# A post-norm attention layer with a token-mix feed-forward on 8 cores: loads, opening products and the hand-over between the two halves re-ordered

## The chip, the cores and the metric

The kernel runs on the 8 cores of one Trainium2 chip. Each core takes two of the 16 sequences and works alone; nothing is exchanged. The time of a run is that of the slowest core, in microseconds (us) on the device. A profile is one execution, recorded on its slowest core, here core 3.

TensorE (PE) multiplies, VectorE (DVE) and ScalarE (ACT) work on elements and read and write the matmul banks (PSUM), GpSimd (POOL) works on elements in SBUF only, and SyncE (SP) issues every DMA from one queue, in program order. Each engine takes its instructions in the order in which they are written and stops at the first whose semaphore is not there yet.

## The reference

```python
# x: (16, 1024, 512), 16 heads of 32, float32
qkv = x @ Wqkv.T + bqkv;  q, k, v = split(qkv)
q, k = rope(rmsnorm(q, gq)), rope(rmsnorm(k, gk))
qf, kf = relu(q), relu(k)                        # per head
vk  = einsum('bhlp,bhld->bhpd', [v, 1], kf)      # linear attention: sums over the sequence
res = einsum('bhpd,bhld->bhlp', vk, qf)
attn = res[..., :-1] / (res[..., -1:] + 1e-6)
x = layernorm(x + rmsnorm(attn @ Wout.T + bout, gout))
# feed-forward with token mix
x_prev = x shifted by one token (zero at the start of a sequence)
xr = mu_r * x + (1 - mu_r) * x_prev;   xk = mu_k * x + (1 - mu_k) * x_prev
out = sigmoid(xr @ W_r.T) * (relu(xk @ W_k.T) ** 2 @ W_v.T)
x = layernorm(x + out)
```

## The kernel before

A core has 2048 tokens: 16 tiles of 128, eight tiles to a sequence (`TB` = 8). Every large product is made three times over, high by high, high by low and low by high part, in four chunks of the 512 inputs: 12 matmuls of 128x512, lines 389 to 392. The high part is a copy by ACT (`x_high`, `w_high`), the low part a subtraction by DVE (`x_low`, `w_low`).

The program is a list of slots. In slots 0 to 15 the core makes key, query and value of tile s (`k_product`, `q_product`, `v_product`). A bias is written into the bank ahead of each product by ACT (`k_bias`, `q_bias`, `v_bias`), DVE multiplies by the norm's gain and by cosine and sine (`k_gain`, `k_parts`, `q_gain`, `q_parts`), POOL adds the two parts (`k_rotate`, `q_rotate`) and makes the inverse root mean squares (`qk_rms`), ACT makes the key features and takes the values (`k_features`, `v_take`), and `kv_product` adds the tile to the sums of its sequence.

At the end of a sequence the sums are folded with the output weights: ACT takes them out (`take_kv`), PE transposes them (`fold_transposes`), spreads the key sums over the partitions (`sums_diag` ahead of `sums_broadcast`), and `fold_product` multiplies by `Wout`. After that, tile n = s - 9 goes through `q_denominator`, `q_scale`, `q_transposes`, `q_high`, `q_low` and `o_product`, and tile m = s - 10 through norm, residual and layer norm to `y_write`. `y_transpose` and two DMAs (`y_leave`, `y_return`) turn each finished tile, so that tokens lie along the free dimension in `yT`.

From slot 16 (`MIX_START`) blocks of two tiles go through the feed-forward while the second sequence's attention outputs are still being made: `before_part` (ACT: (1 - mu) times the earlier token), `mixed` (DVE: plus mu times the token), high and low parts, `key_product`, `receptance_product`, `value_product`. The first block meets the fold of the second sequence, which needs the sums of tile 15.

The order around the change is written out by hand in five lists, one for each engine. In slot 15 of the list of PE stands k, q, `q_transposes(6)`, `kv_product(14)`, v, `o_product(6)`; in slot 16:

```python
q_transposes(n)              # n = 7
kv_product(TILES - 1)
o_product(n)
fold_transposes(1); sums_broadcast(1); fold_product(1)
for i in range(PAIRS): key_product(0, i)
```

## Time and profile before

| | us |
|---|---|
| median of 3 runs (lowest, highest) | 377.22 (376.41, 378.45) |
| the profiled execution, its own time | 376.0 |
| its span, first to last instruction, on the slowest core | 374.2 |
| PE busy | 347.8 (93%) |
| DVE, ACT, POOL busy | 269.1, 227.8, 191.6 |

The profiled execution lies 1.8 us above its span and 1.2 us below the median of the runs. In the rows further down, a row of the order of work gives start, duration, engine, line, operation, what it writes and reads, the shape and how many were merged; the bracket is the idle time just before it and what ended it.

### The profile page before, as it was taken

The page shows a single profiled execution, that of the slowest core. Times are in us where ns is not written, and L with a number is a line of the kernel's source. Part 1 is how long each engine was busy: PE and PEld are TensorE (multiplying, and loading weights), DVE is VectorE, ACT ScalarE, POOL GpSimd, SP SyncE. Part 2 cuts the span into 40 slices and gives each one's busy share as a digit, 9 for nine tenths or more (in the row PEclk, how much of TensorE's full clock was granted, in tenths as well). Part 3 has the DMA queues.
Part 4 walks back from the last instruction along what each step waited for, and adds up shares of the span by engine and source line. Part 5 has one row for each costly group of instructions (what it writes and reads, how often), then busy time and mean ns, then how long its engine had stood idle before and what let it go on. Part 6 is the DMA issues. An engine that isn't in the chain of part 4 may idle for free.

```text
span 374.2 us, 6445 instructions; the slowest of 8 cores (372.4 to 374.2 us)
## 1 busy us (share of the span) xinstructions
PE 347.8 (93%) x2159; PEld 282.0 (75%) x2159; DVE 269.1 (72%) x458; ACT 227.8 (61%) x463; POOL 191.6 (51%) x293
## 2 busy tenths in 40 slices
PE   4998999999999999999699999898998998899993
PEld 3676788887688888888568896785876987797973
DVE  2487666545779788987498987987897849673844
ACT  4576655556666566653779475485565677576651
POOL 1026655442336567655834286385474585616253
PEclk9999999999999999999989999999999999999998
DMA  7986110101101221145360152342332434241011
GB/s 192 309 282 173 30 29 30 31 28 56 58 1 58 59 84 30 44 145 98 118 133 2 28 109 64 77 105 70 71 98 59 84 88 96 74 99 43 30 56 56
DMA packets 54945, 30.83 MB, mean 82 GB/s; under 512 B 35584, under 2 KB 44416, under 8 KB 54912
## 3 DMA queue, kind: packets, MB, share of 16 engines
q1 hardware_dynamic: 54912, 30.42, 29.9%
q8 instruction: 17, 0.28, 0.3%
q14 instruction: 16, 0.13, 0.2%
HBM read 22.02 MB, written 8.39 MB: 81 GB/s over the span
## 4 chain that ended last, share of the span: by engine, by line
PE 41%; DVE 21%; issue 16%; POOL 13%; ACT 8%; DVEq 0%; POOLq 0%; ACTq 0%
DVE area L1011 4%; PE psum_k L389 4%; PE psum_k L392 4%; PE psum_k L391 4%; PE psum_v L389 4%; PE psum_q L389 3%; PE psum_q L392 3%; PE psum_q L391 3%; PE psum_v L391 3%; PE psum_v L392 3%; POOL inv_std L1222 3%; DVE stats L990 3%; DVE q_prod L954 2%; POOL area L1244 2%; PE psum_o L389 2%
## 5 line engine op out<-in xcount | busy, mean ns | idle before, releaser
L1179 POOL TENSOR_TENSOR area<-area 128x256 f32<-128x256 f32 x32 | 23.0, 739 | 55.7 <-DVE area L916 55.7
L1219 POOL TENSOR_SCALAR var_eps<-mean_var 128x1 f32<-128x1 f32 x32 | 9.9, 310 | 69.2 <-DVE mean_var L992 66.8
L389 PE MATMUL psum_q<-wa_hi,key_hi 128*128 128x256 f32 x128 | 37.0, 289 | 1.0 <-DVE wa_lo L1019 1.0
L389 PE MATMUL psum_v<-wa_hi,area_r 128*128 128x512 f32 (+1 forms) x92 | 36.9, 401 | 0.0
L391 PE MATMUL psum_q<-wa_lo,key_hi 128*128 128x256 f32 x128 | 36.2, 283 | 0.0
L392 PE MATMUL psum_q<-wa_hi,key_lo 128*128 128x256 f32 x128 | 36.2, 283 | 0.0
L391 PE MATMUL psum_v<-wa_lo,area_r 128*128 128x512 f32 (+1 forms) x92 | 35.5, 386 | 0.0
L392 PE MATMUL psum_v<-wa_hi,area_r 128*128 128x512 f32 (+1 forms) x92 | 35.4, 385 | 0.0
L1011 DVE SCALAR_TENSOR_TENSOR area<-area,mu 128x256 f32<-128x256 f32 x64 | 30.6, 533 | 4.4 <-ACT area L713 4.4
L745 ACT ACTIVATE y<-h_sum,shift,inv_std 128x512 f32<-128x512 f32 x16 | 13.1, 819 | 31.7 <-POOL shift L1227 31.7
L725 ACT ACTIVATE wa_hi<-area 128x512 fp32r<-128x512 f32 x32 | 19.6, 627 | 19.6 <-DVE area L1011 19.6
L389 PE MATMUL psum_o<-fold_hi,qT_hi 128*128 128x512 f32 x64 | 25.8, 403 | 6.0 <-ACT psum_o L606 6.0
L389 PE MATMUL psum_k<-wa_hi,area_r 128*128 128x512 f32 x64 | 26.5, 414 | 5.1 <-DVE wa_lo L886 3.7
L1244 POOL TENSOR_TENSOR area<-area,y 128x512 f32<-128x512 f32 x15 | 22.8, 1517 | 14.3 <-DVE area L1031 14.3
L1214 POOL TENSOR_TENSOR h_sum<-h_sum,x_res 128x512 f32<-128x512 f32 x16 | 22.0, 1376 | 14.3 <-DVE h_sum L985 14.3
L1179 POOL TENSOR_TENSOR q_ring<-area 128x256 f32<-128x256 f32 x32 | 24.5, 786 | 9.3 <-DVE area L916 9.3
L389 PE MATMUL psum_k<-wa_hi 128*128 128x512 f32 x64 | 25.6, 400 | 3.3 <-POOL wa_lo L1255 3.3
L713 ACT ACTIVATE area<-area,mu_rest 128x256 f32<-128x256 f32 x64 | 27.9, 499 | 0.0
L985 DVE SCALAR_TENSOR_TENSOR h_sum<-psum_o,rms,gain_o 128x512 f32<-128x512 f32 x16 | 12.0, 751 | 20.3 <-POOL rms L1208 20.3
L389 PE MATMUL psum_q<-wa_hi,area_r 128*128 128x512 f32 x64 | 25.8, 403 | 0.7 <-DVE wa_lo L886 0.7
L1024 DVE TENSOR_TENSOR area_r<-area,area_r 128x512 fp32r<-128x512 f32 x16 | 17.2, 1076 | 12.7 <-ACT area L736 12.7
L389 PEld LDWEIGHTS psum_q<-wa_hi,key_hi 128*128 128x128 f32 x128 | 24.5, 191 | 1.7 <-issue 1.6
(171 smaller groups left out, 1082.5 us busy)
## 6 DMA issues: line engine op xcount, KB each, us to landing
area<-x_T SPq DMA_DIRECT2D x16, 256.0 KB, 2.8
x_res<-x SPq DMA_DIRECT2D x16, 256.0 KB, 2.8
y_mid<-y_blocks SPq DMA_DIRECT2D x64, 64.0 KB
area<-y_mid SPq DMA_DIRECT2D x64, 64.0 KB, 2.8
out<-area SPq DMA_DIRECT2D x15, 256.0 KB, 2.1
y<-w_kqv SPq DMA_DIRECT2D x8, 256.0 KB, 7.2
y<-w_ffn SPq DMA_DIRECT2D x6, 256.0 KB, 8.8
q_ring<-w_kqv SPq DMA_DIRECT2D x4, 256.0 KB, 9.6
```

What stands on the lines that cost most here:

```text
L389: nc.tensor.matmul(psum, lhs_hi(c), rhs_hi(c), start=(c == 0 and not onto), stop=False, skip_group_check=onto)
L391: nc.tensor.matmul(psum, lhs_hi(c), rhs_lo(c), start=False, stop=False, skip_group_check=onto)
L392: last = nc.tensor.matmul(psum, lhs_lo(c), rhs_hi(c), start=False, stop=(c == KC - 1), skip_group_check=onto)
L713: nc.scalar.activation((mix_k, mix_r)[i // KC][:, c], yT[:, b % 2, c, 0:BLK], ACT.Copy, scale=mu_rest[:, 1 - i // KC, c:c + 1]).then_inc(a ...
L725: nc.scalar.activation(hi[:, c:c + 2], mix[:, c:c + 2], ACT.Copy).then_inc(a_m, 1)
L745: nc.scalar.activation(dst, src, ACT.Identity, bias=shift[:, place, n:n + 1], scale=inv_std[:, place, n:n + 1]).then_inc(done, 1)
L985: nc.vector.scalar_tensor_tensor(out=h_sum[:, n % 2, :], in0=psum_o[:, :], scalar=rms[:, n, SO:SO + 1], in1=gain_o[:, :], op0=ALU.mult, op ...
L1011: nc.vector.scalar_tensor_tensor(out=mix, in0=yT[:, b % 2, c, 1:BLK + 1], scalar=mu[:, 1 - i // KC, c:c + 1], in1=mix, op0=ALU.mult, op1=A ...
L1024: nc.vector.tensor_tensor(uT_lo[:, 2 * i:2 * i + 2], act_u[:, i], f32(uT_hi[:, 2 * i:2 * i + 2]), ALU.subtract).then_inc(d_ul, 1)
L1179: last = nc.gpsimd.tensor_tensor(parts[0][:, :, side], parts[1][:, :, side], parts[2][:, :, 1 - side], ALU.add)
L1214: nc.gpsimd.tensor_tensor(h_sum[:, n % 2, :], h_sum[:, n % 2, :], x_res[:, n % 2, :], ALU.add) \
L1244: nc.gpsimd.tensor_tensor(z[:, t % 2, :], z[:, t % 2, :], y[:, t % Y_RING, :], ALU.add).then_inc(p_z, 1)
```

## The change

It does the following, in the order of the program.

- SP loads one row of the key bias (2 KB) first, then tile 0, the key weights, tile 1, the query weights with the query bias behind their first chunk, the value weights, and only then the other biases, gains and rotation tables; the whole key bias comes behind tile 2.
- PE opens with four products of ones, puts the key bias of tiles 0 and 1 into their banks by a product of one row of ones with the loaded row (`bias_begins`), with four more products of ones behind the first of the two. ACT's `k_bias(0)` and `k_bias(1)` go away, and ACT takes tile 1 and the squares of key 0 ahead of the query weights.
- `sums_diag` moves from DVE to ACT. In slot 9 `fold_transposes(0)` and `sums_broadcast(0)` stand behind `k_product(9)`, and `fold_product(0)` behind `q_product(9)`.
- In slot 15 PE has the order key, value, query, `kv_product(15)`, `o_product(6)`; the inverse root mean square of the last key is made by itself (`last_k_rms`). In slot 16 the fold stands ahead of `o_product(7)`.
- The mix of block 0 is made in two parts: POOL makes `diff` = token minus earlier token (`first_difference`), DVE makes `mu * diff + earlier token`. ACT's eight `before_part` of block 0 go away.
- The receptance weights are loaded behind the first `y_return`s, and the value weights of the feed-forward right behind them; the low parts of the receptance weights move from POOL to DVE, two chunks in slot 15 and two in slot 16. Inside `area` the pieces are laid out anew.

```diff
+            sp.dma_start(bias_row, b_kqv[0:1, WK]).then_inc(row_in, 16)
             load_x(0)
-            load_bias(WK)
             load_w(WK)
             load_x(1)
+            load_w(WQ, [0])
             load_bias(WQ)
+            load_w(WQ, [1, 2, 3])
+            load_w(WV)
             load_bias(WV)
             load_gain(WK)
...
-            load_w(WQ)
+            load_x(2)
+            load_bias(WK)
             load_gain(WQ)
-            load_w(WV)
-            load_x(2)
...
+            def bias_begins(psum):
+                nc.tensor.matmul(psum[:, :], ones[0:1, :], bias_row, start=True, stop=False, skip_group_check=True)
...
-            for psum in (*psum_k, *psum_q, psum_o, psum_v, psum_t):
+            for psum in (*psum_q, psum_o, psum_v):
                 last = nc.tensor.matmul(psum[:, :], ones_r[:, 0:P], ones_r[:, :], start=True, stop=True)
             last.then_inc(t_begun, 1)
 
+            pe.wait_ge(row_in, 16)
+            bias_begins(psum_k[0])
+            for _ in range(4):
+                nc.tensor.matmul(psum_t[:, :], ones_r[:, 0:P], ones_r[:, :], start=True, stop=True)
...
+                elif s == TB + 1:
+
                     fold_transposes(0)
                     sums_broadcast(0)
+                    q_product(s)
+                    fold_product(0)
+                    kv_product(s - 1)
+                    q_transposes(n)
+                    v_product(s)
+                    o_product(n)
...
+                else:
+
+                    q_transposes(n)
+                    kv_product(s - 1)
+                    v_product(s)
+                    q_product(s)
+                    kv_product(s)
+                    o_product(n)
...
                 if s == MIX_START:
                     q_transposes(n)
-                    kv_product(TILES - 1)
-                    o_product(n)
                     fold_transposes(1)
                     sums_broadcast(1)
                     fold_product(1)
+                    o_product(n)
...
+                if b == 0:
+                    dve.wait_ge(p_d, c // 2 + 1)
...
+                    y_part, rest = diff[:, c], yT[:, 0, c, 0:BLK]
...
+            def first_difference(i):
+                c = slice(2 * i, 2 * i + 2)
+                pool.wait_ge(y_back[0], Y_BACK)
...
+                nc.gpsimd.tensor_tensor(diff[:, c], yT[:, 0, c, 1:BLK + 1], yT[:, 0, c, 0:BLK], ALU.subtract) \
+                    .then_inc(p_d, 1)
```

Three places of the order, before and now. The first is PE's beginning, up to the first chunk of key product 0. `ones_r` is a block of ones, `area` as the first input is the loaded bias row, `wa_hi` and `wa_lo` are the weights' high and low parts. Before:

```order
L521 MATMUL psum_k<-ones_r 128x512 x2
L521 MATMUL psum_q<-ones_r 128x512 x2
L521 MATMUL psum_o<-ones_r 128x512
L521 MATMUL psum_v<-ones_r 128x512
L521 MATMUL psum_t<-ones_r 128x512
L389 MATMUL psum_k<-wa_hi,area_r 128x512
```

Now:

```order
L532 MATMUL psum_q<-ones_r 128x512 x2
L532 MATMUL psum_o<-ones_r 128x512
L532 MATMUL psum_v<-ones_r 128x512
L388 MATMUL psum_k<-area,ones 128x512
L538 MATMUL psum_t<-ones_r 128x512 x4
L396 MATMUL psum_k<-wa_hi,area_r 128x512
L398 MATMUL psum_k<-wa_lo,area_r 128x512
L399 MATMUL psum_k<-wa_hi,area_r 128x512
L388 MATMUL psum_k<-area,ones 128x512
L396 MATMUL psum_k<-wa_hi,area_r 128x512
```

Seven products of ones become eight with a bias product among them, and a second bias product stands behind the first chunk. The second place is SP's queue at the same time; `x_T` are tiles, `w_kqv` weights in chunks of 256 KB, `b_kqv` and `g_kq` biases and gains. Before:

```order
L283 DMA area<-x_T 128x512
L291 DMA area<-b_kqv 128x512
L287 DMA y<-w_kqv 128x512 x4
L283 DMA area<-x_T 128x512
L291 DMA area<-b_kqv 128x512 x2
L294 DMA area<-g_kq 128x512
L328 DMA area<-rope_cos 128x128
L329 DMA area<-rope_sin 128x256
L287 DMA y<-w_kqv 128x512 x4
L294 DMA area<-g_kq 128x512
L287 DMA q_ring<-w_kqv 128x512 x4
```

Now:

```order
L326 DMA area<-b_kqv 1x512
L289 DMA area<-x_T 128x512
L293 DMA y<-w_kqv 128x512 x4
L289 DMA area<-x_T 128x512
L293 DMA y<-w_kqv 128x512
L297 DMA area<-b_kqv 128x512
L293 DMA y<-w_kqv 128x512 x3
L293 DMA q_ring<-w_kqv 128x512 x4
L297 DMA area<-b_kqv 128x512
L300 DMA area<-g_kq 128x512
L336 DMA area<-rope_cos 128x128
L337 DMA area<-rope_sin 128x256
```

The last chunk of the value weights is preceded by 14 pieces of 256 KB instead of nearly 19. The third place is ACT from the squares of key 15 to the sums of the second sequence; `rms` marks `k_features`, `mu_rest` marks `before_part`, `kv_diag` and `kv_sums` are `take_kv`. Before:

```order
L606 ACTIVATE psum_o<-bias_o 128x512
L602 ACTIVATE squares,sum_sq<-psum_q 128x512
L697 ACTIVATE qT_hi<-psum_t 128x512
L745 ACTIVATE y<-h_sum,shift,inv_std 128x512
L598 ACTIVATE wa_hi<-y 128x512 x2
L598 ACTIVATE wa_hi<-q_ring 128x512 x2
L644 ACTIVATE area<-psum_v 128x16x32
L668 ACTIVATE area<-area,rms 128x512
L602 ACTIVATE squares,sum_sq<-psum_o 128x512
L697 ACTIVATE qT_hi<-psum_t 128x512
L606 ACTIVATE psum_o<-bias_o 128x512
L677 ACTIVATE kv_diag<-psum_kv 32x4x32 x4
```

Now:

```order
L636 ACTIVATE psum_o<-bias_o 128x512
L739 ACTIVATE qT_hi<-psum_t 128x512
L628 ACTIVATE wa_hi<-y 128x512 x2
L675 ACTIVATE area<-psum_v 128x16x32
L702 ACTIVATE area<-area,rms 128x512
L785 ACTIVATE y<-h_sum,shift,inv_std 128x512
L632 ACTIVATE squares,sum_sq<-psum_q 128x512
L711 ACTIVATE kv_diag<-psum_kv 32x4x32 x4
L712 ACTIVATE kv_sums<-psum_kv 128x4
L719 ACTIVATE k_diag<-ident,kv_sums 128x128 x4
```

Value and key features of tile 15 come ahead of the squares of its query, and the sums are taken out ahead of everything that belongs to `o_product(7)`.

## Rows read from the trace of the kernel before

**Rows 1.** The page: the span.

```profile
span 374.2 us, 6445 instructions; the slowest of 8 cores (372.4 to 374.2 us)
```

**Rows 2.** The order of work in the opening, core 3, PE.

```profile
1.36 1.22 PE L521 MATMUL psum_k<-ones_r 128*128 128x512 f32 x2 [1.36 <-POOL ones_r L1259]
...
4.08 0.63 PE L521 MATMUL psum_t<-ones_r 128*128 128x512 f32 x1
...
8.43 0.77 PE L389 MATMUL psum_k<-wa_hi,area_r 128*128 128x512 f32 x1 [3.72 <-DVE wa_lo L886]
...
12.39 0.39 PE L389 MATMUL psum_k<-wa_hi,area_r 128*128 128x512 f32 x1
...
30.02 0.47 PE L389 MATMUL psum_k<-wa_hi,area_r 128*128 128x512 f32 x1 [1.30 <-ACT psum_k L606]
```

**Rows 3.** The same stretch, ACT taking weights.

```profile
6.93 0.63 ACT L594 ACTIVATE wa_hi<-y 128x512 fp32r<-128x512 f32 x1 [1.06 <-DMA y<-w_kqv]
...
7.91 0.63 ACT L594 ACTIVATE wa_hi<-y 128x512 fp32r<-128x512 f32 x1 [0.35 <-DMA y<-w_kqv]
...
15.22 0.64 ACT L594 ACTIVATE wa_hi<-y 128x512 fp32r<-128x512 f32 x1 [2.69 <-DMA y<-w_kqv]
```

**Rows 4.** The order of work in the opening, core 1, PE.

```profile
8.21 0.76 PE L389 MATMUL psum_k<-wa_hi,area_r 128*128 128x512 f32 x1 [3.65 <-DVE wa_lo L886]
...
10.91 0.47 PE L389 MATMUL psum_k<-wa_hi,area_r 128*128 128x512 f32 x1
```

**Rows 5.** The same on core 5.

```profile
7.97 0.77 PE L389 MATMUL psum_k<-wa_hi,area_r 128*128 128x512 f32 x1 [3.25 <-DVE wa_lo L886]
...
13.59 0.58 PE L389 MATMUL psum_k<-wa_hi,area_r 128*128 128x512 f32 x1
```

**Rows 6.** The order of work around the first fold, core 3, PE.

```profile
93.60 1.12 PE L446 MATMUL psum_q<-k_diag,ones 128*128 128x512 f32 x2 [0.80 <-DVE area L916]
...
94.16 0.79 PE L389 MATMUL psum_k<-wa_hi,area_r 128*128 128x512 f32 x1
...
107.25 0.39 PE L389 MATMUL psum_o<-fold_hi,qT_hi 128*128 128x512 f32 x1
```

**Rows 7.** The order of work from key product 15 to the first block, core 3, PE.

```profile
169.66 0.39 PE L389 MATMUL psum_k<-wa_hi,area_r 128*128 128x512 f32 x1
...
178.87 0.39 PE L389 MATMUL psum_o<-fold_hi,qT_hi 128*128 128x512 f32 x1
...
181.60 0.60 PE L470 MATMUL psum_t<-ident,q_scaled 128*128 128x128 f32 x4
...
185.42 0.47 PE L389 MATMUL psum_o<-fold_hi,qT_hi 128*128 128x512 f32 x1 [2.81 <-ACT psum_o L606]
...
189.79 0.64 PE L436 MATMUL psum_k<-ident,kv_diag 128*128 128x128 f32 x4
...
194.31 0.68 PE L389 MATMUL psum_q<-wa_hi,key_hi 128*128 128x256 f32 x1
```

**Rows 8.** The same stretch: ACT, POOL, and the line of `sums_diag` (ns min/median/max).

```profile
184.67 0.60 ACT L606 ACTIVATE psum_o<-bias_o 128x512 f32<-128x512 f32 x1 [1.52 <-DVE h_sum L985]
...
187.21 2.52 POOL L1248 TENSOR_TENSOR wa_lo<-q_ring,wa_hi 128x512 fp32r<-128x512 f32 x2
...
L937 DVE TENSOR_SCALAR k_diag<-ident,kv_sums x8: 275/282/1320, 91.5 to 189.7; 128x128 f32<-128x128 f32 x8
```

**Rows 9.** SP's issues in slot 15, and one row of DMA issues (us to landing).

```profile
164.01 0.81 SPq L356 DMA_DIRECT2D y<-w_ffn  x2
...
170.55 5.35 SPq L318 DMA_DIRECT2D area<-y_mid  x8
...
q_ring<-w_ffn SPq DMA_DIRECT2D x2, 256.0 KB, 4.5
```

**Rows 10.** The order of work ahead of the second block, ACT.

```profile
204.73 1.70 ACT L713 ACTIVATE area<-area,mu_rest 128x256 f32<-128x256 f32 x4
...
211.95 0.63 ACT L725 ACTIVATE wa_hi<-area 128x512 fp32r<-128x512 f32 x1 [4.65 <-DVE area L1011]
```

More of the change, by code:

```diff
@@ L283, in load_x, with load_w @@
                 sp.dma_start(xT_in[:, s % 2], x_T[s]).then_inc(x_loaded[s % 2], 16)
-            def load_w(w):
-                for c in range(KC):
+            def load_w(w, chunks=range(KC)):
+                for c in chunks:
                     sp.dma_start(w_stage[w][c], w_kqv[c * P:(c + 1) * P, w * D:(w + 1) * D]) \
@@ L352, in _ @@
                     sp.dma_start(x_res[:, n % 2, :], x[n * P:(n + 1) * P, :]).then_inc(res_loaded[n % 2], 16)
+                if s == MIX_START - 1:
+                    for t in range(BT):
+                        y_return(t)
                 if s == TILES - 1:
@@ L363, in _ @@
                     y_leave(s - Y_LAG)
-                if s == MIX_START - 1:
-                    for t in range(BT):
-                        y_return(t)
                 b, second = mix_slot(s)
@@ L560, in _ @@
                     fold_product(1)
+                    o_product(n)
                     for i in range(PAIRS):
@@ L589, in x_high, with w_high @@
                 nc.scalar.activation(xT_hi[:, s % 2], xT_in[:, s % 2], ACT.Copy).then_inc(a_x, 1)
-            def w_high(w):
-                for c in range(KC):
+            def w_high(w, chunks=range(KC)):
+                for c in chunks:
                     act.wait_ge(w_in[w][c], 16)
@@ L678, in take_kv, with sums_diag @@
                 nc.scalar.activation(kv_sums[:, seq, :], kv_cols[:, :, DH], ACT.Copy).then_inc(a_kd, 1)
+            def sums_diag(seq):
+                act.wait_ge(a_kd, seq + 1)
+                act.wait_ge(out_in, 4 * 16)
+                need(act, t_ks, seq)
+                for c in range(KC):
+                    last = nc.scalar.activation(k_diag[:, c], ident[:, :], ACT.Copy, scale=kv_sums[:, seq, c:c + 1])
+                last.then_inc(a_dg, 1)
             def take_transposes(seq):
@@ L788, in _ @@
                     k_squares(s)
+                if s == LAST:
+                    o_bias(n)
+                    q_high(n)
+                    for c in (0, 1):
+                        mix_w_high(rec_hi, rec_stage, rec_in, a_rec, c)
+                    v_take(s)
+                    k_features(s)
+                    y_write(m)
+                    q_squares(s)
+                    take_kv(1)
+                    sums_diag(1)
+                    break
                 if s == TB + 1:
+                    take_transposes(0)
+                    take_sums(0)
+                    q_squares(s)
                     for c in range(KC):
                         fold_high(0, c)
-                if s + 1 < TILES:
+                if s > 1:
                     k_bias(s + 1)
@@ L795, in _ @@
                     o_bias(n)
[L796 removed]
+                if s >= 2 and s != TB + 1:
                     q_squares(s)
@@ L821, in _ @@
                     q_high(n)
-                    o_bias(n)
-                    take_kv(1)
-                    for i in range(KC):
-                        before_part(0, i)
                     take_transposes(1)
@@ L828, in _ @@
                     take_sums(1)
+                    o_bias(n)
                     mixed_high(0, 1)
-                    for i in range(KC, 2 * KC):
-                        before_part(0, i)
+                    for c in (2, 3):
+                        mix_w_high(rec_hi, rec_stage, rec_in, a_rec, c)
+                    mixed_high(0, 2)
+                    mixed_high(0, 3)
                     o_squares(n)
@@ L930, in k_parts @@
                 times_cos_sin(k_cos[:, :], k_sin[:, :], psum_k[s % 2][:, :], s, d_kp)
-            def sums_diag(seq):
-                dve.wait_ge(a_kd, seq + 1)
-                dve.wait_ge(out_in, 4 * 16)
-                need(dve, t_ks, seq)
-                for c in range(KC):
-                    last = nc.vector.tensor_scalar(k_diag[:, c], ident[:, :], kv_sums[:, seq, c:c + 1], None, ALU.mult)
-                last.then_inc(d_dg, 1)
             def fold_low(seq):
@@ L1104, in _ @@
                 if s == MIX_START:
-                    o_norm(m)
-                    q_low(n)
-                    y_transpose(s - Y_LAG)
-                    sums_diag(1)
                     for i in range(KC):
                         mixed(0, i)
-                    for i in range(PAIRS):
-                        mixed_low(0, i)
+                    q_low(n)
+                    o_norm(m)
+                    mixed_low(0, 0)
+                    mixed_low(0, 1)
                     for i in range(KC, 2 * KC):
@@ L1115, in _ @@
                     h_stats(m)
+                    for c in (2, 3):
+                        mix_w_low(rec_hi, rec_lo, rec_stage, a_rec, d_rec, c)
+                    y_transpose(s - Y_LAG)
                     fold_low(1)
```

181 lines of the change are left out of this document (103 added, 78 removed).

## The prediction

> **What bounds the kernel now.** I read the page first: PE is busy 93% of a span of 374.2 us [rows 1], so only time in which PE stands still, or runs at half its rate, can be won. Then the list of who waited for whom on PE, and the order of work in the three stretches where it names waits of any size. The reader should look at the start of one matmul and that of the next: a 128x512 matmul follows its predecessor after 0.43 us where the clock is at its lower level (1.2 GHz) and after 0.23 us at the upper one (2.4 GHz), so that a product of 12 takes 5.1 or 2.73 us.
>
> There are three such stretches. In the opening PE makes seven products of ones from 1.36 on, stands idle for 3.72 us until the first key weights are there, starts key product 0 at 8.43 and goes at the low clock until 12.39; key product 2 starts only at 30.02, 1.30 us after PE was ready, because ACT's bias for it came late [rows 2]. Around the first fold PE waits 0.80 us for a bank [rows 6]. Around the second, PE waits 2.81 us ahead of `o_product(7)`, for a bias that ACT could write only when DVE had emptied the bank [rows 7, 8], and then that product takes 4.37 us (185.42 to 189.79) where `o_product(6)` took 2.73 (178.87 to 181.60): the clock went down behind the idle time [rows 7]. Between and behind these, PE is paced by its own work or by a loop of the other engines that the edits leave alone, so that what is won in one of the three reaches the end whole.
>
> **The opening.** Weights reach ACT at the pace of the loads: the first chunk of the key weights is the third piece of 256 KB to land, at 6.93, the next follows 0.98 us later [rows 3]. The whole key bias ahead of it becomes a row of 2 KB, so the first chunk should land at 6.93 - 0.98 = 5.95. From landing to product it took 8.43 - 6.93 = 1.50 us [rows 2, 3]; key product 0 starts at 7.45. The query weights, for which ACT waited 2.69 us and until 15.22 [rows 3], land behind six pieces instead of over ten, and stop being a wait. So from the end of key product 0 to key product 2 there are five products of 2.73 us in a row, 13.7 us. Key product 2's bias now stands ahead of the key features on ACT; it needs the key gain and the tables (16 to 17 pieces, landing near 21.4 at 0.98 us each), about 2.0 us of DVE and 0.6 of ACT, so 24.0, which is earlier than PE gets there.
>
> What is unknown is when key product 0 ends. No row of before shows the clock behind such an opening, so I bound it. With the clock up all through, the product is paced by its chunks: the fourth lands at 5.95 + 3 x 0.98 = 8.9 and is multiplied from 10.4 on for 0.7 us: end at 11.1, key product 2 at 24.8, 5.2 us earlier than 30.02. With the clock down: on the eight cores it rose between 2.7 us (core 1, 8.21 to 10.91 [rows 4]) and just over 5.6 us (core 5, 7.97 to 13.59 or little later [rows 5]) after key product 0 began. With core 5's 5.6 to 6.0 us from 7.45, three chunks go at 1.28 us, the bias product of one row among them costs at most twice the 1.12 us of the float32 product in [rows 6], and the last chunk goes fast: end at 14.1, key product 2 at 27.8, 2.2 us earlier. The eight cores differ, and the slowest of them is the time. The engine now works almost without a gap from 1.5 to 7 us, longer than core 1 took to rise [rows 4] and about as long as core 5 [rows 5]. I take the middle, **3.7 us**, with both ends kept.
>
> The extra products of ones and the bias products cost nothing, because they lie in the time in which PE waits for weights (3.72 us [rows 2]) or for the second chunk, 0.98 us behind the first [rows 3]; without that cover they would cost 1.1 us each for the two bias products.
>
> **The first fold.** The 0.80 us [rows 6] go, since by the end of key product 9 the bank is long empty, and one change from float32 products back to the others falls away, whose first matmul takes 0.79 us instead of 0.4. Against this stands that `fold_product(0)` now ends closer to `o_product(0)` by one product, 2.73 us: ACT must copy four folds, write a bias and take the query's high part, and DVE follow, before that product begins. Stepping through these I get a new wait of about 0.5. Bounds: a gain of 1.2, or a loss of 0.3 if that chain is a microsecond longer. I take a gain of **0.6**.
>
> **The second fold.** T is the start of key product 15 (169.66). Before, 24.65 us lie between T and the first product of the first block (194.31), of which 2.81 are idle and 4.37 - 2.73 = 1.64 are low clock [rows 7]. The work in it is the same in the new order, 20.2 us. Where it could wait in the new order, by the durations of before: `kv_product(15)` is due at T + 9.2; its value is taken at T + 7.2 and its key features are ready at T + 8.0, 1.2 us ahead. The sums come out of the bank and are spread by ACT until T + 12.3; PE comes to them at T + 13.4. `fold_product(1)` wants the transposes that ACT copies behind the squares of `o_product(6)` and `q_high(7)`, at T + 14.5, and PE is there at T + 14.2: a wait of 0.3. `o_product(7)` is due at T + 17.6 and its bias written at T + 16.3. The first block's two-part mix on DVE and ACT is done at T + 17.8; PE comes at T + 20.5. So 24.65 becomes 20.5, no idle time is long enough to compare with the 2.81 us that took the clock down, and the gain is **4.1**; bounds 3.0 (next part) and 4.4.
>
> DMAs: before, the four receptance chunks were issued from 164.01 on, T - 5.7, and the eight `y_return` of 5.35 us behind them [rows 9]. Now the eight stand in front. Issued at the latest from T - 5.7 on, they end at T - 0.3, the four at T + 1.4, and with 4.5 us to landing [rows 9] the chunks are there at T + 5.9; as `y_return` no longer stands behind a wait for DVE, probably at T + 3.6. ACT wants them at T + 4.7, and has the 1.2 us of `kv_product(15)` besides. `y_return` of block 1 moves back, since `y_transpose(4)` now comes late in slot 16 on DVE: its data land some 12.5 us behind the first block's start instead of within 3. ACT wants them 10.4 us behind it (204.73 - 194.31), waits 2.1, and has 4.65 us of idle time directly behind [rows 10], so that nobody else waits.
>
> ACT loses the eight `before_part` of block 0 (3.4 us, twice the 1.70 of [rows 10]), which cost only where they delay the fold; that is in the 4.1. POOL gains two differences of about 1.3 us and loses four subtractions of that size (2.52 for two [rows 8]); both beside PE.
>
> A price from the row of `sums_diag`: one of its four operations takes 0.28 us, but up to 1.32 while POOL's subtractions ran [rows 8]. Moved to ACT they are clear of that. But DVE's subtractions for the receptance weights now run beside POOL's differences. If each waits out the other, q gain and parts, the mix and `o_norm(6)` come 2.5 us later, and the bias of `o_product(7)` at T + 18.7 instead of T + 16.3: 1.1 us of the 4.1 go. That is the lower bound above. The Trainium skill ("SBUF — State Buffer", Who interferes with whom) says that a VectorE instruction with two SBUF inputs and a GpSimd instruction that reads SBUF exclude each other for their whole length. By that rule the sum would be that of rival B below; the row shows it for `sums_diag`, not for a subtraction of two SBUF inputs.
>
> **The sum.** 3.7 + 0.6 + 4.1 = 8.4 us. The profiled execution would go from 376.0 to 367.6, its span from 374.2 to 365.8; the median of the runs lay 1.2 us above the profiled one, so **368.8 us**.
>
> **The rivals.** *A, the new opening carries the clock on every core* before key product 0 begins: 5.2 instead of 3.7, so 367.3. For it: core 1 rose 2.7 us after its product began [rows 4], and the products of ones now span about 5.5 us; against it: core 5 [rows 5]. The Trainium skill ("TensorE: Matmul & The Clock Gate", What's actually happening) says that the clock is throttled by default and released by activity, at a point that shifts from run to run; by that rule A is what the products of ones do. *B, POOL and DVE in each other's way* at the second fold: 1.1 less, 369.9. *C, the opening wins only its load order*, the clock stays down on the slowest core: 2.2 instead of 3.7, 370.3. *D, slower:* the receptance chunks come late behind the `y_return`s. ACT's wait for them stands ahead of the value and key features of tile 15, and all that follows on PE waits with it. Each microsecond behind T + 5.9 costs one; landing at T + 14.3 eats the whole gain, from T + 16.2 on the kernel is slower by over 0.5% (above 379.1 us), also because the idle time would take the clock down as before. Against it: 10 us for which no row shows a cause.
>
> **How the numbers follow.** Forecast 0.42, A 0.25, B 0.12, C 0.11, D 0.10, of which 0.06 within 0.5% of 377.22 and 0.04 above. About 0.5% is what a measurement of this kernel can tell from no change. Faster by more than that: 0.90. The range: all gains at their upper ends, 5.2 + 1.2 + 4.4 = 10.8, give 366.4, and the runs spread 0.8 us below their median, 365.6; the lower ends, 2.2 - 0.3 + 3.0 = 4.9, give 372.3, and with 1.2 us of spread above, 373.5. That leaves out D and little more.
>
> **What would show it.** In the changed profile: key weights' first chunk at ACT near 6.0; key product 0 at 7.5 and ending between 11.1 and 14.1; key product 2 between 24.8 and 27.8 without a wait ahead of it; no 0.80 us behind the first transposes; from key product 15 to the first block 20.5 us, with no matmul at 0.43 us between; and from there to the last instruction 179.9 us as before (374.2 - 194.31 [rows 1, 7]). The prediction is wrong if that last stretch changes, if `kv_product(15)` waits, or if key product 2 waits for its bias.

## The result, and the profile after

The changed kernel takes 373.46 us (median of 4 runs, 373.27 to 374.32) where the kernel before took 377.13 beside it: a ratio of 0.9902, interval 0.9876 to 0.9929, or 3.7 us less. A second set on another chip gave 0.9877 (0.9847 to 0.9907). Forecast were 8.4 us less; the time lies at the upper edge of the forecast's range.

The page after, first line; it answers to [rows 1]:

```profile
span 371.5 us, 6449 instructions; the slowest of 8 cores (367.6 to 371.5 us)
```

The eight spans lay within 1.8 us of each other before; now they lie 3.9 us apart. The spread arises in the opening. On the slowest core, core 1, PE's order of work there (start, duration, engine, line, operation), which answers to [rows 2]:

```profile
3.50 2.07 PE L388 MATMUL psum_k<-area,ones 1*128 1x512 f32 x2
5.50 2.08 PE L538 MATMUL psum_t<-ones_r 128*128 128x512 f32 x4
7.38 0.63 PE L396 MATMUL psum_k<-wa_hi,area_r 128*128 128x512 f32 x1
...
8.79 2.07 PE L388 MATMUL psum_k<-area,ones 1*128 1x512 f32 x2
...
16.50 0.57 PE L398 MATMUL psum_k<-wa_lo,area_r 128*128 128x512 f32 x1
16.91 0.40 PE L399 MATMUL psum_k<-wa_hi,area_r 128*128 128x512 f32 x1
...
30.76 0.43 PE L396 MATMUL psum_k<-wa_hi,area_r 128*128 128x512 f32 x1
```

Nothing waits here, and key product 0 starts at 7.38 (forecast 7.45). But the matmuls follow each other at 0.43 us, the lower level (1.2 GHz), all through key product 0 and well into key product 1, until 16.9. Key product 2 starts at 30.76, later than before (30.02). The same on core 2, the fastest:

```profile
8.72 1.12 PE L388 MATMUL psum_k<-area,ones 1*128 1x512 f32 x2
...
10.11 0.40 PE L398 MATMUL psum_k<-wa_lo,area_r 128*128 128x512 f32 x1
...
26.62 0.43 PE L396 MATMUL psum_k<-wa_hi,area_r 128*128 128x512 f32 x1
```

There the upper level comes at 8.7, and key product 2 at 26.62. In the second set another core was slowest; which one is late changes from run to run.

Key product 0 starts at 7.38 on all eight cores, and it isn't the loads that set this. On core 1 ACT had the first chunk at 5.03, and DVE's low part of it was done at 6.39:

```profile
5.70 0.69 DVE L931 TENSOR_TENSOR wa_lo<-y,wa_hi 128x512 fp32r<-128x512 f32 x1 [0.38 <-ACT wa_hi L624]
```

PE was still with its own opening products then.

In both excerpts the last row lasts 0.43, not 0.39: the granted clock is 0.81 there. By stretches, core 1 of the changed kernel; columns are the stretch, its length, busy time of PE, PEld, DVE, ACT and POOL, the granted clock (on this core it reads 1.00 from 12 to 16 us too, where the pitch is that of 1.2 GHz, so that level is read from the pitch), DMA share, GB/s:

```profile
20.00:24.00 4.00, 4.00 (x18) 3.32 (x17) 3.80 (x7) 3.25 (x8) 0.01 (x1) 0.85 1.00 281
...
32.00:36.00 4.00, 4.00 (x46) 3.07 (x46) 3.93 (x7) 1.90 (x4) 3.42 (x7) 0.81 0.70 240
36.00:40.00 4.00, 4.00 (x20) 3.27 (x18) 2.62 (x6) 3.44 (x8) 1.88 (x3) 1.00 0.22 68
```

The first profile of the kernel before has 1.00 in all these stretches. Whether this stage came with the change is one of the questions below.

The first fold after, which answers to [rows 6]: the 0.80 us ahead of the sums are gone, and `o_product(0)` waits only 0.15.

```profile
96.66 1.02 PE L457 MATMUL psum_q<-k_diag,ones 128*128 128x512 f32 x2
97.11 0.79 PE L396 MATMUL psum_q<-wa_hi,area_r 128*128 128x512 f32 x1
...
107.76 0.50 PE L396 MATMUL psum_o<-fold_hi,qT_hi 128*128 128x512 f32 x1 [0.15 <-DVE qT_lo L1016]
```

The second fold, core 1, PE, which answers to [rows 7]. T is 170.59, the start of key product 15.

```profile
170.59 0.39 PE L396 MATMUL psum_k<-wa_hi,area_r 128*128 128x512 f32 x1
...
179.89 0.46 PE L435 MATMUL psum_kv<-area 128*32 128x33 f32 x32
...
183.58 0.60 PE L447 MATMUL psum_k<-ident,kv_diag 128*128 128x128 f32 x4
184.31 1.10 PE L457 MATMUL psum_k<-k_diag,ones 128*128 128x512 f32 x2
185.85 1.10 PE L472 MATMUL psum_k<-wo,kvT 128*128 128x512 f32 x2 [0.45 <-ACT kvT L725]
...
188.96 0.79 PE L396 MATMUL psum_o<-fold_hi,qT_hi 128*128 128x512 f32 x1
189.59 0.39 PE L398 MATMUL psum_o<-fold_lo,qT_hi 128*128 128x512 f32 x1
...
192.13 0.28 PE L396 MATMUL psum_q<-wa_hi,key_hi 128*128 128x256 f32 x1
192.24 0.28 PE L398 MATMUL psum_q<-wa_lo,key_hi 128*128 128x256 f32 x1
```

The 2.81 us of waiting and the slow `o_product(7)` are gone; T to the first block takes 21.54 instead of 24.65 (forecast 20.5). Left are the 0.45 for the transposes and 0.26 ahead of the sums (183.58 to 184.31, where four such transposes took 0.47 before, 189.79 to 190.26). ACT in the same stretch, which answers to [rows 8]:

```profile
176.13 1.16 ACT L628 ACTIVATE wa_hi<-y 128x512 fp32r<-128x512 f32 x2 [0.92 <-DMA q_ring<-w_ffn]
...
180.27 0.82 ACT L785 ACTIVATE y<-h_sum,shift,inv_std 128x512 f32<-128x512 f32 x1 [1.36 <-POOL shift L1300]
180.99 0.58 ACT L632 ACTIVATE squares<-psum_q 128x512 f32<-128x512 f32 x1
```

Two waits stand out: 0.92 us for the receptance chunks, at T + 5.5, and 1.36 us for POOL ahead of `y_write(5)`, behind which the squares of query 15 and the taking of the sums are queued. From the first block to the end it is 371.5 - 192.13 = 179.4 us (before 179.9).

### The profile page after: what moved, and what is told of

Read it like the earlier page. It is cut to its first block, busy times and chain, and to the rows that moved or that the text cites. A ratio compares the mean times of both kernels' runs of the same rounds, so it can differ in the third digit from the quotient of the medians.

```text
span 371.5 us, 6449 instructions; the slowest of 8 cores (367.6 to 371.5 us)
## 1 busy us (share of the span) xinstructions
PE 353.5 (95%) x2164; PEld 285.0 (77%) x2164; DVE 268.8 (72%) x454; ACT 226.8 (61%) x461; POOL 191.6 (52%) x293
## 4 chain that ended last, share of the span: by engine, by line
PE 50%; DVE 20%; POOL 12%; issue 10%; ACT 7%; DVEq 0%; ACTq 0%; POOLq 0%
PE psum_k L396 5%; PE psum_k L398 5%; PE psum_k L399 5%; DVE area L1059 4%; PE psum_v L396 4%; PE psum_q L396 4%; PE psum_q L399 4%; PE psum_q L398 4%; PE psum_v L398 3%; PE psum_v L399 3%; POOL inv_std L1295 3%; DVE q_prod L991 2%; DVE stats L1027 2%; PE psum_o L396 2%; PE psum_o L399 2%
## 5 line engine op out<-in xcount | busy, mean ns | idle before, releaser
L1235 POOL TENSOR_TENSOR area<-area 128x256 f32<-128x256 f32 x32 | 24.1, 774 | 53.0 <-DVE area L961 53.0
L1292 POOL TENSOR_SCALAR var_eps<-mean_var 128x1 f32<-128x1 f32 x32 | 10.7, 336 | 62.4 <-DVE mean_var L1029 59.9
L765 ACT ACTIVATE wa_hi<-area 128x512 fp32r<-128x512 f32 x32 | 19.7, 626 | 20.5 <-DVE area L1059 20.5
L1287 POOL TENSOR_TENSOR h_sum<-h_sum,x_res 128x512 f32<-128x512 f32 x16 | 22.5, 1404 | 14.3 <-DVE h_sum L1022 14.3
L940 DVE TENSOR_TENSOR area_r<-area,area_r 128x512 fp32r<-128x512 f32 x16 | 12.2, 764 | 22.1 <-ACT area_r L619 22.1
L396 PE MATMUL psum_k<-wa_hi,area_r 128*128 128x512 f32 x64 | 26.8, 419 | 0.0
L398 PE MATMUL psum_k<-wa_lo,area_r 128*128 128x512 f32 x64 | 26.4, 413 | 0.0
L399 PE MATMUL psum_k<-wa_hi,area_r 128*128 128x512 f32 x64 | 26.3, 411 | 0.0
L1071 DVE TENSOR_TENSOR area_r<-area,area_r 128x512 fp32r<-128x512 f32 x16 | 17.1, 1070 | 12.3 <-ACT area L776 12.3
```

Source lines behind the costliest of these rows:

```text
L396: nc.tensor.matmul(psum, lhs_hi(c), rhs_hi(c), start=(c == 0 and not onto), stop=False, skip_group_check=onto)
L398: nc.tensor.matmul(psum, lhs_hi(c), rhs_lo(c), start=False, stop=False, skip_group_check=onto)
L399: last = nc.tensor.matmul(psum, lhs_lo(c), rhs_hi(c), start=False, stop=(c == KC - 1), skip_group_check=onto)
L765: nc.scalar.activation(hi[:, c:c + 2], mix[:, c:c + 2], ACT.Copy).then_inc(a_m, 1)
L940: nc.vector.tensor_tensor(xT_lo[:, s % 2], xT_in[:, s % 2], f32(xT_hi[:, s % 2]), ALU.subtract) \
L1071: nc.vector.tensor_tensor(uT_lo[:, 2 * i:2 * i + 2], act_u[:, i], f32(uT_hi[:, 2 * i:2 * i + 2]), ALU.subtract).then_inc(d_ul, 1)
```

## The experiments

The first theory for the opening: the one-row products stand where the clock would rise, and put that off. Its rival: the late rise is chance. For the second fold: ACT is held by POOL's `shift`, or, as a rival, by the late chunks. The table has until when key products 0 and 1 ran at the lower level (the earliest and the latest of the cores where they did), the latest core's start of key product 2, T to the first block (most cores, or the range where they differ), and the ratio to the kernel before on the same chip. A core on which only the first one or two matmuls of key product 0 ran at the lower level isn't counted.

| | lower level until | key product 2 | T to block | ratio (interval) |
|---|---|---|---|---|
| before, first profile | 10.8 to 14.0 | 30.02 | 24.65 | 1 |
| before, profiled again | 10.9 to 14.2 | 30.66 | 24.65 | 1 |
| changed | 8.7 to 16.9 | 30.76 | 21.52 | 0.9902 (0.9876, 0.9929) |
| changed, second set | 8.7 to 16.9 | 30.60 | 21.52 | 0.9877 (0.9847, 0.9907) |
| new opening alone | 8.8 to 16.9 | 30.63 | 24.65 | 1.0001 (0.9988, 1.0014) |
| new folds alone | 12.2 to 14.8 | 30.26 | 21.52 | 0.9886 (0.9870, 0.9903) |
| both bias products first | 10.8 to 12.9 | 28.84 | 21.52 | 0.9848 (0.9833, 0.9862) |
| 128 rows of ones | on no core | 27.02 | 21.52 | 0.9817 (0.9800, 0.9834) |
| 128 rows, 127 of zeros | one core, 12.4 | 28.91 | 21.52 | 0.9824 (0.9801, 0.9847) |
| the same, twice as long | on no core | 28.78 | 21.52 | 0.9811 (0.9785, 0.9836) |
| opening alone, 128 rows | one core, 11.9 | 28.80 | 24.5 | 0.9912 (0.9882, 0.9942) |
| y_write(5) later | 8.8 to 16.5 | 30.56 | 20.83 | 0.9894 (0.9870, 0.9918) |
| receptance chunks first | 8.8 to 16.5 | 30.59 | 21.51 | 0.9898 (0.9881, 0.9915) |
| both mends | one core, 11.7 | 28.56 | 20.8 to 22.5 | 0.9799 (0.9770, 0.9827) |
| both mends, again | two cores, 12.2 | 29.08 | 20.8 to 22.2 | 0.9804 (0.9778, 0.9830) |
| both mends, ten ones | on no core | 27.75 | 20.8 to 21.5 | 0.9817 (0.9772, 0.9863) |

**The halves apart.** The kernel before with the opening alone (load order, `bias_begins`, ACT's order), and the changed kernel with the opening of before:

```diff
 e1: kernel before
-            load_x(0); load_bias(WK); load_w(WK); ...
+            sp.dma_start(bias_row, b_kqv[0:1, WK]); load_x(0); load_w(WK); ...
+            bias_begins(psum_k[0])
 e2: changed kernel
-            sp.dma_start(bias_row, b_kqv[0:1, WK]); load_x(0); load_w(WK); ...
-            bias_begins(psum_k[0])
+            load_x(0); load_bias(WK); load_w(WK); ...
```

> The kernel before with the new opening alone (load order, key bias by one-row products, order on ScalarE), both folds as before. Theory 1 (the opening gives nothing on the slowest core, since the one-row float32 products leave the clock low until 8 to 17 us, and since a stage of 0.81 granted clock follows at 18 to 36 us): key product 2 starts at 26.6 to 30.8 us depending on the core, the 0.81 stage is there, and the time is within 0.5% of the kernel before (375.5 to 378.5). Rival (the forecast: the opening alone is worth 3.7 us): 373.5. The stage of 0.81 absent here would say that it has to do with the folds or with the session.

> The changed kernel with the opening of before, the new first and second fold kept. Theory 1: clock up at 11 to 14 us as before, no stage of 0.81, key product 2 at 28 to 30 us, last projection ahead of the second fold to the first block's key product 21 to 21.6 us; time 372.4 to 373.5, so no slower than the changed kernel with its new opening. Rival (the opening did give something on the whole): 2 us slower than the changed kernel, 375 or more. If the 0.81 stage shows here too, it isn't the opening's.

The opening is worth nothing (1.0001), the folds all of it (0.9886). Against the expectation, the folds' kernel showed the 0.81 stage as well, although its opening is that of before. So the kernel before was profiled once more.

> The kernel before, unchanged, profiled once more. Question: whether the stage of 0.81 granted clock at 18 to 37 us, seen in the changed kernel and in each experiment so far but not in the first profile of before, comes with the new opening. Theory 2 (it does not: the experiment with the opening of before had it too): the stage shows here on most cores, and the span is 1 to 2 us above 374.2. Rival (it is the new kernels' denser work): no stage, key product 2 at 28 to 30, span 372 to 374.5.

Core 2 of the kernel before, by stretches:

```profile
20.00:24.00 4.00, 4.00 (x17) 3.25 (x16) 2.56 (x4) 3.02 (x7) 0.00 (x0) 0.87 0.96 307
24.00:28.00 4.00, 4.00 (x17) 3.31 (x16) 3.86 (x8) 2.97 (x8) 1.63 (x4) 0.81 0.70 239
28.00:32.00 4.00, 3.05 (x12) 2.25 (x11) 3.93 (x8) 2.66 (x5) 3.94 (x5) 0.81 0.49 167
```

The stage is there, even with PE idle for 0.95 us within it, and the span is 375.5. So it doesn't come with the change; the first profile of before was an execution without it, which may be part of why its 376.0 us lay below the median. Both sides pay it, so it is no cost of the change; what it does to the opening's sum is taken up in the next section.

**Where the one-row products stand.** Both go ahead of the four products of ones:

```diff
             bias_begins(psum_k[0])
+            bias_begins(psum_k[1])
             for _ in range(4):
...
-                               meanwhile=(lambda: bias_begins(psum_k[1])) if s == 0 and w == WK else None)
```

> The changed kernel with both one-row bias products ahead of the four products of ones, so none stands within key product 0. Theory 1a (the clock doesn't rise while one-row products are among the work, and rises at most 6 us after them): they end at 7.6, the clock is up by 13.6 on every core, key product 2 at 28.8 or earlier on the slowest core, time 371.3 to 372.7. Rival 1b (the late rise is chance or comes from something else): rise still as late as 15 to 17 us on some core, time 373 to 374.

Every core was up by 12.9, though key product 0 starts 1.7 us later (9.08); the spread over the cores shrank and the ratio fell to 0.9848. As theory 1a said.

**One row against 128.** First with ones in place of the bias, then with the right numbers in row 0 and zeros in the others:

```diff
-                nc.tensor.matmul(psum[:, :], ones[0:1, :], bias_row, start=True, ...)
+ e4            nc.tensor.matmul(psum[:, :], ones[:, :], f32(ones_r[:, :]), start=True, ...)
+ e8            nc.tensor.matmul(psum[:, :], ones[:, :], bias_row[:, :], start=True, ...)
+ e8, DVE   nc.vector.memset(bias_row[:, :], 0.0).then_inc(row_zero, 1)
+ e8, SP    sp.wait_ge(row_zero, 1)
+ e8, SP    sp.dma_start(bias_row[0:1], b_kqv[0:1, WK]).then_inc(row_in, 16)
```

> The changed kernel with the two bias products made with 128 rows (float32 ones times float32 ones in place of one row of bias, so the key bias of tiles 0 and 1 is left out and a constant stands there); same places, same free size and type. Theory 1a with one row as the cause: no core is at the low level later than about 11 us, key product 2 at 24.8 to 27 us (the 0.81 stage included), time 369.5 to 371. Rival 1c (float32 itself, not the row count): each product takes as long and the rise comes as late as in the changed kernel, up to 17 us, time 373 to 374.

> The changed kernel with the bias products made over 128 rows again, but with the right result: row 0 of the bias tile is loaded, the other 127 rows are zeros that VectorE writes at the start. Theory 1a in the form rows (what keeps the clock down is that one row is used, whatever the numbers in it): as with 128 rows of ones, clock up by 11 us on every core, key product 2 at 26.3 to 27.1, time 369.8 to 371. Theory 1a in the form numbers (rows of zeros are as good as none): low until up to 17 us, time 373 to 374.

The run with ones, core 2, PE:

```profile
3.37 1.59 PE L388 MATMUL psum_k<-ones_r,ones 128*128 128x512 f32 x2
4.29 1.59 PE L538 MATMUL psum_t<-ones_r 128*128 128x512 f32 x4
6.67 0.47 PE L396 MATMUL psum_k<-wa_hi,area_r 128*128 128x512 f32 x1 [0.78 <-DVE wa_lo L931]
6.98 0.40 PE L398 MATMUL psum_k<-wa_lo,area_r 128*128 128x512 f32 x1
```

The 128-row pair begins at 3.37, where the one-row pair had begun at 3.50; the products of ones behind it are over at 5.89 (6.67 less 0.78), and key product 0 goes at the upper level from its first matmul. So it does on all cores but for one matmul of core 5. In the run with zeros, in which the row is loaded behind tile 0, seven cores did the same but for one matmul of core 7 (the eighth comes further down); so it isn't the numbers in the rows. Both runs lie some 0.8% below the changed kernel. Theory 1a stood; float32 itself (1c) fell.

The 0.92 us that the next expectation gives for a 128-row product is a misreading of mine: behind a float32 pair the next row begins half a pair early. From pair to pair it is 1.87 at the lower level, as for one row (3.50 to 7.21 for two pairs with both ahead). So the length was equal already, and the next run makes it twice that. A second float32 product was put beside each:

```diff
+                nc.tensor.matmul(psum_t[:, :], ones[:, :], f32(ones_r[:, :]), start=True, stop=True)
                 nc.tensor.matmul(psum[:, :], ones[:, :], bias_row[:, :], start=True, ...)
```

> The changed kernel with 128-row bias products as above, and one more 128-row float32 product of ones beside each, into a bank that nobody reads yet, so that the two places take about as long on TensorE as with one row (each one-row product took 2.07 us, each of 128 rows 0.92). Theory 1a (rows): clock up by 11 to 12.4 us on every core all the same, time within 0.5 us of the run with zero rows (369.9 to 370.9 on that chip; ratio 0.981 to 0.984). Rival 1d (it was the length of the two products that put the rise off): low until 14 to 17 on some cores, ratio 0.988 to 0.991.

Core 1:

```profile
4.08 2.08 PE L389 MATMUL psum_t<-ones_r,ones 128*128 128x512 f32 x2 [0.51 <-DMA area<-b_kqv]
5.95 1.91 PE L390 MATMUL psum_k<-area,ones 128*128 128x512 f32 x2
6.88 2.59 PE L540 MATMUL psum_t<-ones_r 128*128 128x512 f32 x4
9.30 0.39 PE L398 MATMUL psum_k<-wa_hi,area_r 128*128 128x512 f32 x1
```

The first bias place takes about 3.7 us here, nearly twice the 2.0 of one row (3.50 to 5.50), and still no core's key products ran low; 0.9811. Key product 0 only starts later on some cores (9.30). The length (1d) fell.

**The opening by itself, mended.** The kernel before with the new opening and 128-row products:

> The kernel before with the new opening alone, the bias products made over 128 rows (127 of zeros). With one-row products the opening alone had a ratio of 1.0001. If one-row products were all that spoiled it, this opening gives 2.5 to 3.7 us by itself: ratio 0.990 to 0.9935, key product 2 at 25.8 to 28.9. If the opening has another flaw that the new folds hide, the ratio stays over 0.996.

0.9912 instead of 1.0001: 0.9% of 377.7, or 3.3 us (by the interval 2.2 to 4.5), is what the opening gives once the one-row products are out of it.

**The second fold.** Two edits to the changed kernel, in two runs:

```diff
 e6, ACT
                     k_features(s)
-                    y_write(m)
                     q_squares(s)
...
+                    y_write(m - 1)
                     mixed_high(0, 2)
 e7, SP
-                    for t in range(BT): y_return(t)
                     for c in range(KC):
                         sp.dma_start(rec_stage[c], mix_weights(0, c)).then_inc(rec_in, 16)
+                    for t in range(BT): y_return(t)
```

> The changed kernel with one step of ScalarE moved: the write of y of tile 5, which waits 1.36 us for GpSimd ahead of the last query squares, goes behind the receptance weights of the next slot. Theory 3 (the 1.0 us by which the second fold missed the forecast is this wait: it delays the squares, the taking of the sums and their spreading, for which TensorE waits 0.26 and 0.45 us): the wait of 0.45 ahead of the fold goes or falls under 0.1, last projection to first block falls from 21.5 to 20.7 to 21.0, time 0.5 to 0.8 us under the changed kernel (372.7 to 373.0). Rival 3b (it is the late receptance chunks, for which ScalarE waits 0.92): under 0.3 us of change.

> The changed kernel with the four receptance chunks issued ahead of the eight y_returns, as before the change, and the value weights behind them. Rival 3b: the ScalarE wait of 0.92 us for the chunks goes, and what follows is earlier: last projection to first block at 20.6 to 21.0, time 372.7 to 373.0. Theory 3: the wait goes, but what is ahead of the last squares is still held by GpSimd, so under 0.3 us of change, or a loss if the block's data come later: 373.3 to 374.5.

With `y_write(5)` later, core 1 of that run, ACT and then PE:

```profile
176.01 1.16 ACT L628 ACTIVATE wa_hi<-y 128x512 fp32r<-128x512 f32 x2 [1.02 <-DMA q_ring<-w_ffn]
...
179.78 0.60 ACT L632 ACTIVATE squares<-psum_q 128x512 f32<-128x512 f32 x1 [1.09 <-PE psum_q L399]
```

```profile
183.36 0.60 PE L447 MATMUL psum_k<-ident,kv_diag 128*128 128x128 f32 x4
183.80 1.02 PE L457 MATMUL psum_k<-k_diag,ones 128*128 128x512 f32 x2
184.93 1.10 PE L472 MATMUL psum_k<-wo,kvT 128*128 128x512 f32 x2
```

The wait for the chunks is still there (1.02), the one for POOL and both of PE's are gone, and T to the first block is 20.83 on all eight cores. With the chunks first, the row of ACT shows no wait for them, and the 1.36 for POOL stays:

```profile
174.93 1.15 ACT L627 ACTIVATE wa_hi<-y 128x512 fp32r<-128x512 f32 x2
...
180.10 0.82 ACT L784 ACTIVATE y<-h_sum,shift,inv_std 128x512 f32<-128x512 f32 x1 [1.36 <-POOL shift L1299]
```

T to the first block stays at 21.51. Theory 3 stood, 3b fell; 0.92 us of waiting on ACT were off the path. In the ratio the 0.69 us can hardly be seen (0.9894), as the opening's spread lies over it.

Why POOL is late for `y_write(5)` can be read from the changed kernel, core 1:

```profile
178.23 0.69 POOL L1292 TENSOR_SCALAR var_eps<-mean_var 128x1 f32<-128x1 f32 x1
179.01 0.86 POOL L1295 TENSOR_TENSOR inv_std<-var_eps,half 128x1 f32<-128x1 f32 x1
```

The same two took 0.22 and 0.56 for the tile before (165.82, 166.13). From the first of them to the end of `shift` it is 2.00 us instead of 1.23, which is 0.77 of the 1.36 that ACT waited. In that time DVE made the first two low parts of the receptance weights (178.17 to 179.45), which the change gave to it. That DVE holds POOL up here is argued from these rows; no run takes the two apart.

**Together.** The zero rows and the later `y_write(5)`, and the changed kernel beside them:

> The changed kernel with both mends: the key bias by products of 128 rows (row 0 the bias, 127 rows of zeros) and the write of y of tile 5 moved behind the receptance weights. If the two add up: key product 2 at 25.8 to 28.9, last projection to first block 20.83 on every core, ratio to the kernel before 0.9802 to 0.981 (the 0.9824 of the first mend alone, less 0.69 us), that is about 7.2 to 7.5 us less than before on the same chip. If the second mend only moves a wait, the ratio stays at 0.982.

> The changed kernel itself once more, so that it shares a chip with the others. Low clock until 8 to 17 us depending on the core, key product 2 at 26.6 to 30.8, ratio 0.9902 within its interval (0.988 to 0.993).

0.9799 against 0.9877 on one chip. On four cores the two add up (20.8); on cores 4 and 5 T to the first block was 22.4 to 22.5, as the granted clock went to 0.81 there a second time. On core 7 it was 21.59, and there it was the receptance chunks: ACT waited 3.15 us for them, and PE 0.70 ahead of `kv_product(15)`. So the wait for the chunks is off the path at 0.92 us, but not at any length. Core 4, by stretches:

```profile
172.00:176.00 4.00, 4.00 (x19) 3.29 (x18) 3.96 (x8) 2.48 (x4) 2.81 (x5) 1.00 0.75 269
176.00:180.00 4.00, 4.00 (x47) 3.07 (x46) 2.63 (x6) 3.08 (x11) 3.68 (x7) 0.82 0.41 113
```

**What is left of the opening.** With four products of ones and with ten:

```diff
-            for _ in range(4):
+            for _ in range(10):
                 nc.tensor.matmul(psum_t[:, :], ones_r[:, 0:P], ones_r[:, :], start=True, stop=True)
```

> The kernel with both mends and four products of ones once more, on the same chip as the run with ten: ratio 0.9799 within its interval (0.977 to 0.983), key product 2 at 26 to 28.6, with the latest core one that stood idle ahead of key product 0 and lost its clock.

> The kernel with both mends, and ten products of ones in place of four behind the first bias product. In the run with zero rows one core (core 2) had its clock up at 3.5, then stood idle for 1.91 us ahead of key product 0, and was at the low level again from 8.97 to 12.4; its key product 2 came at 28.91 where the others had 25.8 to 26.8. Theory 4 (idle time ahead of key product 0 is what is left of the opening's loss): with six more products, 1.4 us at the upper level, no core is low after key product 0 has begun, key product 2 at or under 27.8 on every core, time 0.3 to 0.8 us under the run beside it with four. Rival 4b (the clock falls there for another reason, or the extra products make key product 0 late): key product 2 as late as 28.5 to 29 on some core, time the same or up to 1 us more.

With four, core 1:

```profile
4.30 1.67 PE L539 MATMUL psum_t<-ones_r 128*128 128x512 f32 x4
8.23 0.77 PE L397 MATMUL psum_k<-wa_hi,area_r 128*128 128x512 f32 x1 [2.26 <-DVE wa_lo L932]
8.79 0.63 PE L399 MATMUL psum_k<-wa_lo,area_r 128*128 128x512 f32 x1
...
28.78 0.43 PE L397 MATMUL psum_k<-wa_hi,area_r 128*128 128x512 f32 x1
```

The four ones are over at 5.97 (8.23 less 2.26), where they would have ended at 6.95 at the lower level (the bias pair from 3.37 on at 1.87, four at 0.43), so the upper level had been reached; PE stood still for 2.26 us, and key product 0 ran low until about 11.5. The latest core, core 7, had stood still for 2.43 us, the late cores of the runs before this one for 1.91 to 2.18. (That the clock was up at 3.5 on one of them, as the expectation above says, is a misreading of mine: the bias product that began there, at 3.47, took 2.08 us, the lower level's length.) With ten, core 1:

```profile
4.61 3.09 PE L539 MATMUL psum_t<-ones_r 128*128 128x512 f32 x10
7.58 0.47 PE L397 MATMUL psum_k<-wa_hi,area_r 128*128 128x512 f32 x1
7.89 0.39 PE L399 MATMUL psum_k<-wa_lo,area_r 128*128 128x512 f32 x1
```

No core's key products ran low, and the latest key product 2 came at 27.75 instead of 29.08: theory 4 was right on the place. The time was not better all the same: 0.9817 against 0.9804, each within the other's interval. On this chip the stage of 0.81 lasted until 39 to 41 us on die 0 in both runs, came back there in short stretches later, and with ten products once more from 52 to 58 on cores 0 and 1. Whether that took the gain, and whether the extra products bring it about, stays open.

## Why the prediction was wrong, step by step

- **The opening: 3.7 forecast, 0.0 measured** (ratio 1.0001, so within 0.5 us). This is the step that failed. The load order did its part (first chunk at ACT at 5.03, forecast 5.95; no wait for key product 2's bias). The failed sentence is that the bias products "cost nothing, because they lie in the time in which PE waits", and with it the bound that the clock is up at most 6.0 us after key product 0 begins. It came up as much as 9.5 us after it (16.9 on core 1), 6.1 us after the second one-row product had ended; that is about as long as the slowest core had needed from key product 0 in [rows 5]. I counted the one-row products' length and took them for the same kind of work as the products of ones. In time they weren't covered either: the first chunk was ready for PE at 6.39, and PE busy with them until 7.38. That this comes to the 7.45 of the forecast is luck: the chunk came 0.9 us early, and the products took that up. With 128 rows the same opening gave 3.3 us, near the forecast, though with a key product 2 at 25.96 to 28.80 instead of 24.8 to 27.8. Rival A's condition, the clock up before key product 0 begins, was met on no core of the changed kernel, and on seven with 128 rows of ones; C foresaw the clock down on the slowest core, but with the same bound and so at 2.2 us.
- **A second term of the opening** was too small: the five products up to key product 2 were put at 13.7 us. On core 2 they took 14.7 (11.95 to 26.62) without a wait, as the granted clock was 0.81 from about 19 us on. The latest key product 2 of the kernel before is only 0.6 later with that stage (30.66) than without it (30.02). That it loses less there, because it waits there anyway, is argued and not tested.
- **The first fold: 0.6 forecast, 0.4 measured.** From key product 3, mostly clear of the 0.81 stage, to T it took 130.26 us before (39.40 to 169.66) and 129.90 after (40.69 to 170.59). The mechanism was right; the new wait was 0.15 where 0.5 was expected.
- **The second fold: 4.1 forecast, 3.1 to the first block and 3.6 to the end.** Mechanism right, size off by 0.5 to 1.0. 0.69 us is `y_write(5)`, which waits for POOL's `shift` ahead of the last squares; I had left that wait out of ACT's chain, as e6 shows. Another 0.4 only changed sides: the slow first matmul behind float32 products (0.63 us to the next) is now that of `o_product(7)`, and no longer the first block's, where it took 0.52 instead of 0.12 [rows 7]. That is why the last stretch, forecast unchanged at 179.9, fell to 179.4.
- **The DMAs:** the chunks came at T + 5.5, between the T + 3.6 and T + 5.9 forecast, and the wait cost nothing, as e7 shows. D didn't occur in this profile: PE had no wait there but the 0.45 and 0.26. B's consequence didn't either: the bias of `o_product(7)` was written from 186.81 on, T + 16.2 (forecast 16.3). But part of what B describes is in the trace, by another path: POOL's operations up to `shift` took 0.77 us longer beside DVE's subtractions, and ACT waited for them. So T to the first block came out near B's sum (1.0 us of the 4.1 lost, where B has 1.1), though not where B said.
- **The sum on like terms:** 0.0 + 0.4 + 3.6 = 4.0 us, against 3.7 and 4.6 by the two sets' ratios. The forecast was made against a profiled execution without the 0.81 stage; both kernels have that stage in most executions.

The Trainium skill ("TensorE: Matmul & The Clock Gate", What's actually happening) says that the throttled state is the default and that activity releases it. The traces agree as far as they go: behind 128-row products the upper level was there when key product 0 began (6.1 to 9.3 us) or within its first two matmuls, on every core but the five that had stood still for 1.91 to 2.43 us ahead of it; behind one-row products PE was just as busy, and its key products ran low until 8.7 to 16.9 on every core. "PE is busy" was not enough to forecast the level.

## What to carry to other kernels

A product that fills a gap is not free because the gap was idle: look at whether the clock comes up behind it, and whether the gap is still there in the new order. A bias put in by a one-row product belongs where the clock is up already, or is made over 128 rows with zeros. Where cores start together and the slowest decides, bound the start by the latest core of the new order, not by a spread measured in another.

## What was not expected of the hardware

- A float32 pair of 512 columns takes 1.86 us with one row and 1.87 with 128 at the lower level, but the upper level came early only behind the latter.
- 2.26 us without work ahead of key product 0 were followed by 3.3 us at the lower level, although the upper one had been reached before.
- The granted clock of 0.81: on every core of every profile but one from 15 to 25 us on, for 6 to 25 us, and then 1.00 again though PE stayed busy. In several runs it came back in short stretches on one die (changed kernel, cores 4 and 5: around 200, 222 and 302 us). The Trainium skill ("TensorE: Matmul & The Clock Gate", Seeing it yourself) describes a peak-current limiter that takes a die to 13/16 of its clock once three of its cores run dense matmuls and holds it while the load lasts. 13/16 is 0.81; here, though, the stage ended with PE busy without a gap before and after (both mends, core 0: 0.81 from 24 to 26 us, 1.00 from 28 to 30, with the DMA share at 1.04 and 1.10), and one execution of before went without it. On that the measurement decides.
